# Second attention layer: maxima handed over per four heads, a shorter lead, chunks inside the rounds, and plain rows in the parked projections

## What was changed

In the second layer a shift now hands over four heads (four shifts a block, was two of eight heads), the lead is 28 units (was 44), and block 1's first two chunks and first stack move from the part ahead of the rounds into rounds 0 and 2 of block 0; the same steps of later blocks move from rounds 12 and 14 of two blocks before to rounds 0 and 2 of one block before. In both layers a parked row is stored once and in its own place, and a stack takes twelve transfers of 16 partitions. The reordering of weight columns on ScalarE goes, and w0 and the constants are loaded in single transfers behind one semaphore.

```diff
-    lead = 48 if rope else 44
+    lead = 48 if rope else 28
...
-        plan += maxima(0, 12) + chunks(1, 0) + maxima(12, 20) + chunks(1, 1) + [("stack", 1, 0)] + maxima(20, 32) + [("shift", 0, 0)] + maxima(32, lead)
+        plan += maxima(0, 16) + [("shift", 0, 0)] + maxima(16, lead)
         slots = [
-            lambda b: ([], [], [], []),
-            lambda b: ([], [], [], [("heads", b - 1, 3)]),
+            lambda b: ([], [], [], [("chunk", b + 1, 0)]),
+            lambda b: ([], [("shift", b, 1)], [], [("heads", b - 1, 3)]),
+            lambda b: ([], [], [], [("chunk", b + 1, 1), ("stack", b + 1, 0)]),
             lambda b: ([], [], [], [("out", b - 1, 0)]),
             lambda b: ([], [], [], [("proj", b - 1, 0)]),
+            lambda b: ([], [("shift", b, 2)], [], [("heads", b, 0)]),
             lambda b: ([], [], [], [("proj", b - 1, 1)]),
-            lambda b: ([], [], [("norm", b - 1, 0)], [("heads", b, 0)]),
-            lambda b: ([], [("shift", b, 1)], [("norm", b - 1, 1)], [("chunk", b + 1, 2)]),
-            lambda b: ([], [], [], [("chunk", b + 1, 3), ("stack", b + 1, 1)]),
-            lambda b: ([], [], [], [("xt", b + 2, 0), ("xt", b + 2, 1)]),
-            lambda b: ([], [], [], [("heads", b, 1)]),
+            lambda b: ([], [], [], [("chunk", b + 1, 2)]),
+            lambda b: ([], [], [("norm", b - 1, 0)], [("chunk", b + 1, 3), ("stack", b + 1, 1)]),
+            lambda b: ([], [("shift", b, 3)], [("norm", b - 1, 1)], [("heads", b, 1)]),
             lambda b: ([], [], [], [("value", b + 1, 0)]),
             lambda b: ([], [], [], [("value", b + 1, 1)]),
-            lambda b: ([], [], [], [("chunk", b + 2, 0)]),
+            lambda b: ([], [], [], [("xt", b + 2, 0), ("xt", b + 2, 1)]),
             lambda b: ([], [("shift", b + 1, 0)], [], [("heads", b, 2)]),
-            lambda b: ([], [], [], [("chunk", b + 2, 1), ("stack", b + 2, 0)]),
+            lambda b: ([], [], [], []),
             lambda b: ([], [], [], []),
         ]
-        ahead = {r: [("convert", r - 6, 0)] for r in range(6, 6 + F_CH)}
+        ahead = {r: [("convert", r - 8, 0)] for r in range(8, 8 + F_CH)}
...
+            L.shifts = 2 if r else 4
+            L.heads = H // L.shifts
...
@@ sync, chunk: park
-                        for part, first, end, by in ((st_hi, 0, 2 - which, 2 - which), (st_lo, 1 + which, 1 + which, 1)):
-                            copies = (end - first) // by + 1
-                            for o in range(2):
-                                for to, at, n in cuts:
-                                    rows = part[c % 2][o * P // 2:(o + 1) * P // 2, None, at:at + n].bitcast(f32)
-                                    sp.dma_start(park[b % 2, which, half, o, first:end + 1:by, :, to:to + n].rearrange("s m t -> m s t"),
-                                                 rows.to_broadcast([P // 2, copies, n])).then_inc(L.parked[c % 2], 16)
+                        for i, part in enumerate((st_hi, st_lo)):
+                            for to, at, n in cuts:
+                                sp.dma_start(park[b % 2, i, which, half * P:(half + 1) * P, to:to + n],
+                                             part[c % 2][:, at:at + n].bitcast(f32)).then_inc(L.parked[c % 2], 16)
@@ sync, stack
-                        for which, stacks in enumerate((qs, ks)):
-                            first = L.col_at[0] if which else 0
-                            for o in range(2):
-                                rows = park[b % 2, which, j, o].rearrange("s (r p) t -> (s r) p t", p=4)
-                                sp.dma_start(stacks[b % 2][64 * o:64 * o + 3 * HD, 4 * j:4 * j + 4, first:].bitcast(f32),
-                                             rows[:, :, first:]).then_inc(L.stacked[j], 16)
+                        for which, (stacks, order) in enumerate(((qs, (0, 1, 0)), (ks, (0, 0, 1)))):
+                            for seg, i in enumerate(order):
+                                heads = park[b % 2, i, which, j * P:(j + 1) * P, :].rearrange("(p o r) t -> o r p t", o=2, r=HD)
+                                for odd in range(2):
+                                    at = 64 * odd + HD * seg
+                                    first = L.col_at[0] if which else 0
+                                    sp.dma_start(stacks[b % 2][at:at + HD, 4 * j:4 * j + 4, first:].bitcast(f32),
+                                                 heads[odd][:, :, first:]).then_inc(L.stacked[j], 16)
@@ sync, shift
-                        sp.dma_start(park_m[b % 2, j], nm_t[j][:].bitcast(f32)).then_inc(L.shift_parked, 16)
-                        sp.wait_ge(L.shift_parked, 16 * (2 * b + j + 1))
-                        sp.dma_start(qs[b % 2][48:113:64, 4 * j:4 * j + 4, :].bitcast(f32),
-                                     park_m[b % 2, j].rearrange("(p o) t -> o p t", o=2)).then_inc(L.shifted[j], 16)
+                        hs, pairs = slice(L.heads * j, L.heads * (j + 1)), slice(L.heads // 2 * j, L.heads // 2 * (j + 1))
+                        sp.dma_start(park_m[b % 2, hs], nm_t[j % 2][0:L.heads, :].bitcast(f32)).then_inc(L.shift_parked, 16)
+                        sp.wait_ge(L.shift_parked, 16 * (L.shifts * b + j + 1))
+                        sp.dma_start(qs[b % 2][48:113:64, pairs, :].bitcast(f32),
+                                     park_m[b % 2, hs].rearrange("(p o) t -> o p t", o=2)).then_inc(L.shifted[j], 16)
@@ tensor, score
-                        if j % (8 * L.per_quad) == 0:
-                            pe.wait_ge(L.shifted[quad // 2], 16 * (b + 1))
+                        if j % (L.heads * L.per_quad) == 0:
+                            pe.wait_ge(L.shifted[4 * quad // L.heads], 16 * (b + 1))
```

More of the change, by code:

```diff
@@ L224, in build @@
         probs = place("probs", [P, P_RING, T], f32)
-        w0_raw = place("w0_raw", [P, 4, KD, D], f32, at=top[0] - 4 * P_RING * T)
         v_aug = [place(f"v_aug{i}", [P, NT, H, 32], f32) for i in range(2)]
@@ L231, in build @@
         roped = [place(f"roped{i}", [P, T], f32) for i in range(4)]
-        w1_raw = place("w1_raw", [P, 2, KD, D], f32, at=top[0] - 4 * 4 * T)
         rot = place("rot", [P, 2, T], f32)
@@ L306, in build @@
         assert top[0] <= done_at
-        park = nc.dram_tensor("park", (2, 2, 2, 2, 3, P // 2, T), f32).ap()
-        park_m = nc.dram_tensor("park_m", (2, 2, 8, T), f32).ap()
+        park = nc.dram_tensor("park", (2, 2, 2, D, T), f32).ap()
+        park_m = nc.dram_tensor("park_m", (2, H, T), f32).ap()
         park_c = nc.dram_tensor("park_c", (B, E_N, T), f32).ap()
@@ L321, in build @@
         ld_w0, ld_w1, ld_nat, ld_rest = sem("ld_w0"), sem("ld_w1"), sem("ld_nat"), sem("ld_rest")
-        ld_rope, ld_gate, w_paired = sem("ld_rope"), sem("ld_gate"), sem("w_paired")
         pool_chain = sem("pool_chain")
@@ L355, in layer @@
             L.shift_parked = sem(f"l{n}_shift_parked")
-            L.shifted = [sem(f"l{n}_shifted{i}") for i in range(2)]
+            L.shifted = [sem(f"l{n}_shifted{i}") for i in range(L.shifts)]
             if r:
@@ L368, in build @@
         L0, L1 = layer(0, 3), layer(1, 4)
-        STACK_N = 4
+        STACK_N = 12
         STACK_SET, V_SET = [2, 5], [3, 6]
@@ L376, in parked @@
         def parked(L, c):
-            return L.parked[c % 2], (128 if L.rope and c % 2 else 64) * (c // 2 + 1)
+            return L.parked[c % 2], (64 if L.rope and c % 2 else 32) * (c // 2 + 1)
         moe = Phase()
@@ L426, in build @@
         spread_b = [bank[2], bank[3], bank[2], side_b]
-        MOE_SPLIT, MOE_LOGITS, MOE_CHOOSE, MOE_SPREAD, MOE_PARK, MOE_PAIR = 3, 5, 6, 8, 12, 24
+        MOE_SPLIT, MOE_LOGITS, MOE_CHOOSE, MOE_SPREAD, MOE_PARK = 3, 5, 6, 8, 12
         FFN_SPLIT = 10
@@ L438, in _ @@
                 if b == 0:
[L439 to L447, removed]
+                    sp.dma_start(w0[:], w0_d).then_inc(ld_w0, 16)
+                    for dst, src in ((rope, rope_d), (hmask, hmask_d), (bmask, bmask_d), (tailm, tail_d), (bern, bern_d),
+                                     (ident, ident_d)):
+                        sp.dma_start(dst[:], src).then_inc(ld_w0, 16)
             sp.dma_start(x_nat[:], x_nat_d.rearrange("(n p) d -> p n d", p=P)).then_inc(ld_nat, 16)
-            for dst, src in ((wr, wr_d), (gsc, gsc_d), (usc, usc_d), (iota, iota_d)):
+            for dst, src in ((wr, wr_d), (bqk, bqk_d), (gsc, gsc_d), (usc, usc_d), (iota, iota_d)):
                 sp.dma_start(dst[:], src).then_inc(ld_rest, 16)
@@ L526, in _ @@
                     sp.wait_ge(ln_done, B)
-                    sp.dma_start(w1_raw[:], w1_d[:, 0:2]).then_inc(ld_w1, 16)
-                    sp.dma_start(w1[:, 2:4], w1_d[:, 2:4]).then_inc(ld_w1, 16)
+                    sp.dma_start(w1[:], w1_d).then_inc(ld_w1, 16)
                     for dst, src in ((bv, bv_d), (bo, bo_d), (dsc, dsc_d)):
                         sp.dma_start(dst[:], src.partition_broadcast(P)).then_inc(ld_w1, 16)
-                    for p in range(4):
```

(34 more changed lines are left out.)

## The program it belongs to

```python
def _L1_attn_ref(x, wq, bq, wk, bk, wv, bv, wo, bo):
    q = (x @ wq.T + bq).reshape(B, S, H, Hd).transpose(0, 2, 1, 3)
    k = (x @ wk.T + bk).reshape(B, S, H, Hd).transpose(0, 2, 1, 3)
    v = (x @ wv.T + bv).reshape(B, S, H, Hd).transpose(0, 2, 1, 3)
    scores = jnp.einsum('bhqd,bhkd->bhqk', q, k) / jnp.sqrt(jnp.asarray(Hd, x.dtype))
    weights = jax.nn.softmax(scores, axis=-1)
    out = jnp.einsum('bhqk,bhkd->bhqd', weights, v)
    return out.transpose(0, 2, 1, 3).reshape(B, S, D) @ wo.T + bo
```

## The kernel as it stood

| what | value |
|---|---|
| median of 3 runs | 1338.51 us (1335.09 to 1342.71) |
| profiled execution, its own time | 1337.62 us |
| its span | 1335.8 us |
| PE busy | 1161.4 us (87%) |
| VectorE busy | 821.3 us (61%) |
| ScalarE busy | 483.8 us (36%) |
| DMA share of the chain that ended last | 5% |
| second attention, first chunk to last rounds | about 870 to 1140 us |

### Profiler output for the unedited kernel

How to read it: one execution, slowest core, us unless ns; L and a number is a source line. 1 busy time by engine, 2 the same in 40 slices (tenths; PEclk the granted TensorE clock), 3 DMA queues, 4 the chain that set the end, 5 groups by cost and what they waited for, 6 DMA issues and landing times.

```text
span 1335.8 us, 16253 instructions
## 1 busy us (share of the span) xinstructions
PE 1161.4 (87%) x5872; PEld 753.9 (56%) x5872; DVE 821.3 (61%) x1674; ACT 483.8 (36%) x872; POOL 178.0 (13%) x121
## 2 busy tenths in 40 slices
PE   4589988989966899999999999667899999889996
PEld 1243333434435688888888888533344443368885
DVE  3556657564765857666656656536688887544444
ACT  2015543545422323222222222110666666742221
POOL 5412131120111101101101100140001010110000
PEclk9678987987757999999999999775899999999998
DMA  7524151331011142232132111066054634000000
GB/s 229 116 58 92 44 111 29 77 53 37 2 39 58 42 143 92 63 99 94 62 99 92 63 64 56 0 152 132 26 120 96 122 85 129 2 0 17 13 4 32
DMA packets 49472, 94.91 MB, mean 71 GB/s; under 512 B 11600, under 2 KB 22384, under 8 KB 45808
## 3 DMA queue, kind: packets, MB, share of 16 engines
q1 hardware_dynamic: 49392, 93.87, 27.4%
HBM read 68.57 MB, written 25.27 MB: 70 GB/s over the span
## 4 chain that ended last, share of the span: by engine, by line
PE 66%; DVE 18%; DMA 5%; issue 3%; ACT 3%; POOL 3%; SPq 2%; DVEq 0%; POOLq 0%; ACTq 0%
PE bank L1306 23%; PE bank L1315 13%; PE bank L1253 7%; PE bank L1268 6%; PE bank L1191 5%; DVE mx L993 3%; PE bank L1234 3%; DMA ks<-park 3%; PE bank L1297 2%; DVE stats L791 2%; SPq L495 1%; PE bank L1218 1%; ACT probs L693 1%; DMA park<-st_lo 1%; PE bank L1278 1%
## 5 line engine op out<-in xcount | busy, mean ns | idle before, releaser
L993 DVE TENSOR_REDUCE mx<-bank 128x1 f32<-128x307 f32 (+1 forms) x512 | 269.5, 574 | 85.1 <-PE bank L1234 84.3
L693 ACT ACTIVATE probs<-bank 128x512 f32<-128x512 f32 (+1 forms) x448 | 243.9, 593 | 170.9 <-PE bank L1253 170.4
L1234 PE MATMUL bank<-ks,qs 48*128 48x308 f32 (+1 forms) x512 | 201.5, 476 | 41.9 <-DVE mx L993 31.9
L1253 PE MATMUL bank<-qs,ks 64*128 64x512 f32 (+1 forms) x448 | 174.1, 490 | 20.4 <-ACT probs L693 16.4
L1253 PEld LDWEIGHTS bank<-qs,ks 64*128 64x128 f32 (+1 forms) x448 | 71.4, 188 | 185.5 <-ACT probs L693 128.5
L741 ACT ACTIVATE silu<-bank 128x512 f32<-128x512 f32 x96 | 57.4, 598 | 280.5 <-PE bank L1306 280.5
L1306 PE MATMUL bank<-x_th,m_hi 128*128 128x512 f32 x384 | 152.5, 397 | 6.7 <-DVE prod L1058 6.7
L1306 PE MATMUL bank<-x_th,m_lo 128*128 128x512 f32 x384 | 151.7, 395 | 0.0
L1306 PE MATMUL bank<-x_tl,m_hi 128*128 128x512 f32 x384 | 150.4, 392 | 0.0
L1058 DVE TENSOR_TENSOR prod<-bank,silu 128x512 f32<-128x512 f32 x96 | 66.2, 690 | 123.4 <-PE bank L1306 123.4
L1234 PEld LDWEIGHTS bank<-ks,qs 48*128 48x128 f32 x512 | 92.6, 211 | 82.9 <-DVE mx L993 62.3
(11 more groups left out here) (167 smaller groups left out, 1686.6 us busy)
## 6 DMA issues: line engine op xcount, KB each, us to landing
park<-st_hi SPq DMA_DIRECT2D x48, 256.0 KB, 3.5
qs<-park SPq DMA_DIRECT2D x32, 384.0 KB, 5.6
c_wide<-park_c SPq DMA_DIRECT2D x64, 192.0 KB, 2.8
m_raw<-in_moe SPq DMA_DIRECT2D x8, 1152.0 KB, 6.3
c_wide<-park_c SPq DMA_DIRECT2D x64, 128.0 KB, 2.8
park<-st_lo SPq DMA_DIRECT2D x48, 128.0 KB, 3.4
ks<-park SPq DMA_DIRECT2D x16, 384.0 KB, 9.8
c_wide<-park_c SPq DMA_DIRECT2D x64, 64.0 KB, 2.7
```

The source lines that it names most:

```text
L693: nc.scalar.activation(probs[0:n, s % P_RING, :], score_b[s % SCORE_N][0:n, :], ACT.Exp, scale=HD ** -0.5).then_inc(L.exp_done, 1)
L993: V.reduce_max(mx[:, par, qt, h:h + 1], max_b[n % MAX_N][:, first:], AX).then_inc(L.max_done, 1)
L1234: mm(max_b[n % MAX_N][:, first:], qs[b % 2][rows, h // 2, qt * P:(qt + 1) * P], ks[b % 2][rows, h // 2, first:], start=True, stop=True).th ...
L1253: mm(score_b[s % SCORE_N][0:n, :], ks[b % 2][rows, h // 2, at:at + n], qs[b % 2][rows, h // 2, :], start=True, stop=True).then_inc(L.score ...
```

## Forecast, written ahead of the run

The prediction had PE set the pace in the rounds and exposed transfers at the second layer's start. Start -20, chunks and shifts +8, parks -2, round 12 waits +22, stacks +4: +12 us, or 1350 us, range 1323 to 1385.

## On the chip

Run time went up by 0.86%.

| kernel | median, us | against the kernel before, 95% interval |
|---|---|---|
| before | 1338.51 (11 runs, 1334.22 to 1344.30) | |
| changed | 1349.44 (11 runs, 1344.50 to 1360.64) | 1.0086 (1.0063 to 1.0109) |

The change makes the kernel 10.9 us slower. The profiled execution of the changed kernel took 1344.50 us with a span of 1342.7 us, the fastest of its eleven runs, so the two traces differ by 6.9 us and not by the 10.9 of the medians.

The account below looks back on a forecast made before the run.

Parts of the forecast that it names:

- The wait at round 12: Second layer, blocks 0 to 2: PE stands 7 us for the last four heads' shift, three times, 22 us.
- The mechanism in the queue: SyncE issues that shift behind round 8's stack; ready after about 19.6 us, while rounds 9 to 11 last about 12.
- The start: Second layer's start: sixteen maxima and block 1's two chunks leave it; first score 19 to 21 us earlier, -20 in sum.
- Chunks and shifts moved into the rounds: Second layer's rounds: two chunks near 2 us each, eight more shifts about 0.5 us each; 8 us given back.
- The stacks of twelve transfers: Both layers: stacks to 16 partitions 2 to 3 us slower, about 3 us at some four places; +4 in sum.
- -2 and +4: Sum's terms: shorter parks save about 2 us at the kernel's start; slower twelve-transfer stacks cost 4 us.
- The strongest way to the other side: Twelve transfers overlap, stacks land 5 us sooner, round 12's wait shrinks to about 3 us a block; about 1328 us.

## Looking back

### Why the prediction came out right, and which of its terms did not

The prediction was 1350 us; the changed kernel took 1349.4. The main cause of the slowdown is the one it named: SyncE issues the shift of the last four heads behind the stack that the end of round 8 starts, and PE stands at round 12 until the shift has come back. With that stack issued behind the shift, and every other engine's instructions unchanged, the kernel took 1319.5 us: the order on one queue costs 29.9 us, more than the change loses, and without that cost the change is faster than the kernel before (ratio 0.9874, 0.9813 to 0.9935).

- **The wait at round 12.** Forecast as about 7 us in each of three blocks, 22 in all; the trace has 7.32, 6.53 and 6.87, 20.7 us. The forecast stopped there, and this term is too small: the clock was left out. By the end of each of these waits the granted clock is at its lower level (0.52, 0.66 and 0.61 mean over the ten microseconds that hold the end), and the next round runs slowly. With the stack issued behind the shift PE's waits for shifts fell by 19.6 us and its busy time for the same matmuls by 7.6 us: waits and clock together are 27 us between the two traces, and 29.9 between the medians.
- **The mechanism in the queue.** In block 1 of the changed kernel the shift's 8 KB were ready at 1015.9; their store was issued at 1023.7, since SyncE first waited for the parks and issued the stack's twelve transfers, and had landed at 1031.9. Issued ahead of the stack the same store took 2.1 us. The Trainium skill states in "DMA: Bandwidth & Descriptors", section "Queues, rings and completion order", that transfers issued from SyncE share one row of rings and that each DMA engine consumes the descriptors of a ring in order; 8.3 us against 2.1 for the same store agrees with that. Whether its place in the rings or the bandwidth that it shared with the stack made the store slow, no run separates.
- **The start.** The second layer's first score was forecast 19 to 21 us earlier; measured 23.8 (68.9 to 45.1 us from the layer's first transposes). The forecast had PE wait for the first shift behind the second stack. The shift met only the end of that stack: its store, issued at 898.0, had landed at 901.5, while PE was busy with the next twelve maxima, and the first score at 904.3 did not wait for it. Most of this is the order: with the new order alone, on the old parked rows, the stage took 47.3 us. A chunk is also parked in two transfers and no longer in four, and the first stack was issued 13.3 us after the first transposes, and 16.7 before.
- **Chunks and shifts moved into the rounds.** Forecast 8 us. With the second stack issued behind the shift, first score to first `f_silu` is 260.7 us against 249.0 in the kernel before, so 11.7 us; 2.7 of them are waits that are left, at round 8 behind the first stack, which the forecast did not name.
- **The stacks of twelve transfers.** This is the step that failed. Stacks were forecast 2 to 3 us slower, a size that no row was given for, costing 3 us at some four places, those of the first layer included, and 4 us in the sum (which does not follow from its own four times three). The stacks are slower by about that: the last one took 14.1 us from its first issue to its landing (1090.9 to 1105.0), and 11.8 before (1098.75 to 1110.55); the eight of the second attention took 11.8 to 14.6 us, and 11.1 to 12.3 before. But together with the shorter parks ahead of them they cost no time. In the first layer a k chunk was parked in eight transfers of 0.6 us of SyncE each and is now parked in four of 0.4 to 0.5, so a stack starts sooner: in the traces the parks began at 159.5 and the stack at 166.1 before, at 158.6 and 161.7 after. With the parked rows, the narrow stacks, the single loads and no reordering of weight columns, but the old order, the kernel was 5.9 us faster than before (1.2 to 10.4), where the forecast had 2 us of loss (-2 and +4). How much of that is the parks and how much the loads, no run separates.
- **Why the sum still came out.** Errors of opposite sign nearly cancelled, and that is luck. The rounds lost 38.7 us and not 30 (8 + 22), mostly for the clock; the start gained 23.8 and not 20, and what lies ahead of the second layer gained 8.0 where -2 and +4 had it lose 2. The stages add up to the difference of the traces: -8.0 - 23.8 + 11.7 + 27.0 = +6.9 us. Part of the 8.0 is not settled: the new order alone, with the first layer's code untouched, reached the first expert `silu` at 411.3 us where the kernel before did at 415.3, with a granted clock of 0.89 and not 0.79 from 210 to 240 us. The three traces with the new rows reached it at 406.7 to 407.2 us.

The strongest way to the other side, stacks that land 5 us sooner, did not come about: stacks are slower. Nor was their length what mattered: with the new order on the old stacks of four transfers the same three waits were 7.0 to 8.5 us, and the kernel took 1358.0 us.

### What to carry to other kernels

When one queue issues both bulk loads and small transfers that the next stage waits for, read its order like an engine's: issue the small, urgent one first, and count for a transfer behind a bulk load the wait and issue time of the load as well as its flight. Here moving work off the start into the rounds paid (1319.5 us against 1339) only when the transfer that round 12 waits for was no longer issued behind it. A stall of the tensor engine costs its length and, where the granted clock falls, the slow stretch that follows.

### What the runs showed of the hardware

- Three stalls of PE of about 7 us came with another 7 us in all through the lower clock (27.0 us of stage time against 19.6 of waits between two kernels that differ in SyncE's order alone; PE was busy for 249.9 us and 242.3 us with the same 1360 matmuls).
- The last stack of the second attention, 1.57 MB, moved at about 112 GB/s to 16 partitions at a time (14.1 us from first issue to landing) and at 133 GB/s to 48 partitions at a time (11.8 us). The Trainium skill, in "SBUF — State Buffer", section "Door 1: The DMA port swizzle", lists, measured at 1 MiB, 104 GB/s for partitions 0 to 15, 189 for 0 to 31 and 196 for 0 to 63. The narrow stack is close to the first of these, and the wide one stayed well under the other two.
- Issue time on SyncE did not follow the rows of a park: 128 rows stored once took 0.34 us (high part) and 0.43 us (low part) in the median, while before 64 rows stored twice took 0.61 and 64 rows stored once 0.70. A k chunk of the first layer, with half as many transfers, took 1.7 us of SyncE and no longer 5.1.
